# Graph-network chain on one core: loops over blocks written out in full

**Profile.** The page is one execution under the profiler, slowest core; times in us unless marked ns, Lnnn a source line. Parts: engine busy times, 40 slices in busy tenths (PEclk is TensorE's granted clock), DMA queues, the critical chain, the costliest instruction groups (busy, mean ns, idle before and its releaser), DMA issues. The chain is left out here.

```text
span 13037.4 us, 279441 instructions
## 1 busy us (share of the span) xinstructions
PE 9642.3 (74%) x80887; PEld 8501.0 (65%) x80888; DVE 7856.3 (60%) x22966; ACT 4420.7 (34%) x9661; POOL 8079.3 (62%) x8266
## 2 busy tenths in 40 slices
PE   5888888887998997888666666666666666666665
PEld 4777777775887886888455555545555554555553
DVE  6766666666766662111466666666666666666666
ACT  2444444444333320000133333333333333333333
POOL 5555555553766664444177777747777765777773
PEclk9877777778999998989655555555555555555555
DMA  4555555554665666767233433323343333333332
GB/s 136 174 167 166 167 167 168 167 163 115 191 188 161 185 171 218 250 213 251 68 96 96 96 96 96 96 60 96 96 96 96 96 77 79 96 96 96 96 96 50
DMA packets 1402712, 1723.20 MB, mean 132 GB/s; under 512 B 392504, under 2 KB 1132979, under 8 KB 1400986
## 3 DMA queue, kind: packets, MB, share of 16 engines
q1 hardware_dynamic: 753754, 705.87, 18.2%
q10 hardware_dynamic: 384064, 707.19, 16.8%
q0 software_dynamic: 263424, 292.78, 12.1%
HBM read 1347.67 MB, written 357.22 MB: 131 GB/s over the span
## 5 line engine op out<-in xcount | busy, mean ns | idle before, releaser
L2085 POOL DMA_INDIRECT rows<-gat_table,wgt x2457 | 2338.0, 952 | 1309.1 <-issue 747.8
L2085 POOL DMA_INDIRECT Y<-gat_table,wgt x2394 | 2279.0, 952 | 729.6 <-issue 729.6
L912 POOL DMA_INDIRECT bins<-scratch,slots x1288 | 1288.3, 1000 | 1205.2 <-DVE slots L1178 423.1
L979 PE MATMUL bank<-xT 112*64 112x120 f32 (+1 forms) x12688 | 1516.3, 282 | 0.0
L924 POOL DMA_INDIRECT rows<-node_table,idx x1106 | 1132.0, 1024 | 527.7 <-issue 331.7
L979 PEld LDWEIGHTS bank<-xT 112*64 112x64 f32 (+1 forms) x12688 | 1448.1, 148 | 12.0
L2098 PE MATMUL scores<-ident,rep 128*128 128x128 f32 x2436 | 611.0, 429 | 1108.8 <-ACT rep L2181 1108.8
L2098 PE MATMUL scores<-ident,scratch 128*128 128x128 f32 x2415 | 605.6, 429 | 1020.8 <-ACT scratch L2181 1020.8
L1268 ACT ACTIVATE xT<-xT 112x256 f32<-112x256 f32 x1586 | 657.5, 415 | 2054.3 <-DVE xT L1106 1559.7
L2139 PE MATMUL bank<-sel,msg 128*72 128x32 f32 x9702 | 1308.6, 309 | 0.0
L2139 PEld LDWEIGHTS bank<-sel,msg 128*72 128x72 f32 x9702 | 1215.6, 237 | 44.5
(11 more groups left out here) (260 smaller groups left out, 19398.7 us busy)
## 6 DMA issues: line engine op xcount, KB each, us to landing
work<-in_dst_rows SPq DMA_DIRECT2D x693, 448.0 KB
xT<-bins ACTq DMA_DIRECT2D x1586, 119.0 KB
adj<-work ACTq DMA_DIRECT2D x598, 240.0 KB
work<-adj ACTq DMA_DIRECT2D x184, 780.0 KB
xT<-adj ACTq DMA_DIRECT2D x184, 780.0 KB
work<-near_table SPq DMA_DIRECT2D x988, 128.0 KB
near_table<-work SPq DMA_DIRECT2D x598, 128.0 KB
bins<-zeros ACTq DMA_DIRECT2D x46, 1547.0 KB, 8.7
```

The source lines that it names most:

```text
L912: nc.gpsimd.indirect_dma_start(bins, bass.IndirectOffsetOnAxis(slots[u % 2][:, r * G + j:r * G + j + 1], 0), binf[r][:, j, :], None).then_ ...
L979: last = nc.tensor.matmul(sums[u % SR][0:width, 0:MW], cellf[k % RR][0:SL, c, 0:width], far_hot[k % RR][0:SL, c * MW:(c + 1) * MW], start= ...
L2085: nc.gpsimd.indirect_dma_start(rows[s][:, j, :], None, gat_table, bass.IndirectOffsetOnAxis(edge_sources[:, s * G + j:s * G + j + 1], 0)). ...
```

**Starting point.**

| what | value |
|---|---|
| median of 3 runs | 13041.51 us (13038.86 to 13047.06) |
| profiled execution | 13039.16 us, span 13037.4 us |
| instructions in the span | 279441 |
| TensorE matmul busy | 9642.3 us (74%) |
| VectorE busy | 7856.3 us (60%) |
| ScalarE busy | 4420.7 us (34%) |
| GpSimd busy | 8079.3 us (62%) |
| granted TensorE clock, whole run | 0.68 of full |

**Computes.**

```python
# first layer, three times (mean passes sage0, sage1, sage2)
msg = relu(x[src] + edge_attr @ emb_ea)
agg = segment_sum(msg, dst) / maximum(segment_sum(1, dst), 1)
x = agg @ Wl + bl + x @ Wr             # relu after the first two
# second layer, twice (weighted passes gin0, gin1)
agg = segment_sum(edge_weight[:, None] * x[src], dst)
x = relu(agg @ W1.T) @ W2.T
# third layer: x[dst] * W summed by dst; fourth layer: three attention passes
```

**Patch.** The loop of `over_blocks` is replaced by writing out every block, so that block numbers, counts waited on and addresses are constants on all engines. `wait` raises `s_passed` only if a count is not a constant, and two such increments on VectorE go.

```diff
             def rest(fori):
-                with fori(1, B // UB) as it:
-                    for u in range(UB):
-                        body(it * UB + u, u, it)
-                for b in range(UB * (B // UB), B):
+                for b in range(UB, B):
                     body(b, b % UB, b // UB)
             return rest
...
             for s, c in some:
                 engine.wait_ge(s.handle, s.at(c))
-            if some:
+            if any(not isinstance(c, int) for s, c in some):
                 engine.sem_inc(s_passed.handle, 1)
...
                         ve.wait_ge(q["ids_split"].handle, q["ids_split"].at(b + 1))
-                        ve.sem_inc(s_passed.handle, 1)
...
                         ve.wait_ge(q["bins_hot"].handle, q["bins_hot"].at(b + 1))
-                        ve.sem_inc(s_passed.handle, 1)
```

**Predicted.** TensorE was taken to bound the mean passes. From 13041 us, 107 us for their loops, 16 us for the weighted passes and 20 us for the increments were subtracted, giving 12,898 us, range 12,800 to 12,980 us.

**Effect.** Run time went down by 3.0%.

The kernel takes 12651.79 us (12644.31 to 12664.05, 8 runs) against 13040.47 us before, a ratio of 0.9702 with a 95% interval of 0.9691 to 0.9712: 389 us or 2.98% faster. The forecast was 12,898 us in a range of 12,800 to 12,980 us; the direction was right and the gain 2.7 times the forecast one.

What follows compares the result with a forecast made beforehand.

Steps and rivals of the forecast that it cites:

- the increments at 20 us: First six blocks: dropping the increment behind every constant wait speeds them a little, an estimate of 20 us.
- the first mean pass at 33 us: First mean pass: writing out the loop saves 0.07 us a piece over 36 blocks of 13 pieces, 33 us.
- the two later mean passes at 31 and 43 us: Second and third mean pass: writing out 30 blocks each saves 0.08 and 0.11 us a piece, 31 and 43 us.
- the first sum: Three mean passes: loop turns and waits on computed values cost 33, 31 and 43 us, together 107 us.
- the slower looped stretch at an equal clock: Mean passes: looped pieces take longer than written-out ones, granted clock within 0.02, so the difference is the loop's cost.
- 8 us from each weighted pass: Two weighted passes: 8 us saved in each, 16 us, as most idle time there is no loop turn.
- the wait on VectorE: Weighted pass: 66.8 us of TensorE's idle time, taken as a true wait on VectorE.
- stall on fetching the longer program: Rival: each engine stops 16 us at every sixth block of straight code, adding 448 us, near 13,346 us; slower 0.03.

**Why the prediction was right in direction and wrong in size.**

**Main cause.** The kernel got 389 us (2.98%) faster because fewer instructions stand between a semaphore's arrival and the work that waits for it, on engines that answer one another at every step, and because TensorE no longer stops at the loop turns of the mean passes. Two parts of nearly equal size add up. With the loop removed and all unused increments kept, the kernel takes 0.9857 of the time before (1.43 points, about 187 us): 116 us of it lie in the first mean pass, for the most part not assigned to an engine, and 62 us in the two later ones, nearly all at TensorE's own turns. Leaving out the increments brings the other 1.55 points, about 200 us; put back on the four engines beside TensorE they take the whole of it away again (0.9861), on TensorE alone no part that its interval shows (0.9705 against 0.9702), and on VectorE alone 1.14 points (0.9816).

**Failed: the increments at 20 us.** The forecast put them at an estimate of 20 us, as a gain of the first six blocks, "with nothing that shows it directly". They are worth about 200 us, in all blocks. With an increment behind it a wait is an instruction of its own, and the next one starts only when it has passed: in a weighted pass VectorE answered TensorE's sums 0.33 us after their end before, 0.26 us with all blocks written out and the increments put back, and 0.14 us after the change. With as many increments placed ahead of the waits, so that the next instruction can carry the wait itself, the answer took 0.14 us again, and the second mean pass took 762.8 us as without increments (762.6) and not 773.5 as with increments behind; the kernel took 0.977 of the time before and not 0.9861, with 3,750 instructions more. That an instruction which waits on several engines may get separate semaphore instructions ahead of it stands in the Trainium skill, Perfetto Trace Analysis, "Identifying Dependency Chains"; the trace agrees: after the change VectorE's second addition of a block, which waits for TensorE and for VectorE's own first one, has one semaphore instruction ahead of it (at 4804.67 us) for one of the two. The increments added 258,578 - 246,601 = 11,977 more such instructions.

**Failed: the first mean pass at 33 us.** The forecast compared the looped stretch (4.99 us a piece) with the written-out one (4.92 us) of the kernel before. Two things were wrong with that. The window of the written-out stretch, from 200 to 520 us, began 12 us ahead of the first piece that it counted; from that piece on, five blocks take 310/65 = 4.77 us a piece:

```profile
212.00:522.00 310.00, 26.81 (x65) 0.81 0.58 175
```

which gives 468 x 0.22 = 103 us for the loop, and writing out alone saved 116 us. And the written-out blocks of before carry the increments, so they are no picture of the kernel after; the same five blocks there take 294/65 = 4.52 us:

```profile
209.00:503.00 294.00, 26.81 (x65) 0.86 0.62 184
```

The pass lost 255 us in all.

**Right: the two later mean passes at 31 and 43 us.** They lost 30 and 47 us, 23 and 40 of it by writing out alone. That the first sum fits so closely is in part luck: it was meant for the loop alone, and 7 us in each pass came from the increments. TensorE's own loop is nearly all of the 23 and 40: looping on TensorE alone brought 18 and 39 us back, on VectorE alone 0 and 1 us. The clue that was read from the trace, the slower looped stretch at an equal clock, was the right one. The Trainium skill, Advanced Engine Details and Errata, "Control Flow Timing", gives about 108 ns for a compare-and-branch. The trace does not agree for TensorE: its branch back lasted 3.7 to 4.9 us at the eight turns of these two passes and 0.21 to 0.24 us in the weighted ones, and its products stopped for 2.82 and 2.58 us at one of the eight; the measurement decides.

**Mis-sized and for the wrong reason: 8 us from each weighted pass.** They lost 22 and 27 us, and about 1 us and nothing by writing out alone. Writing out did shorten TensorE's gaps in the first of them, from 78.1 to 65.3 us in all, but the same products were busy for 11.5 us longer at a granted clock of 0.96 instead of 0.98. Leaving out the increments then brought the gaps to 60.5 us and the clock to 0.99. The gap ahead of the next block's products fell from 1.86 to 1.38 us. With VectorE's increments back the pass took 609.3 instead of 587.6 us, 15.0 us of that in products at a clock of 0.97 and 6.7 us in gaps. Why the clock falls there stays open: the gaps were 1.52 to 1.56 us long with it at 0.96 and 0.97, and longer, at 1.86 us, with it at 0.98. The forecast had set the wait on VectorE aside as a true wait, and VectorE's answers were the place of the gain.

**Right: no stall on fetching the longer program.** Slower had been seen at 13,346 us if every sixth block of straight code stopped for 16 us. The instruction queues moved 10.98 and 4.75 MB after, 10.62 and 6.73 MB before, and the later mean passes run at 1.52 and 1.53 us a piece throughout. The gap of 16 us that this rival was modelled on was no such stop: TensorE waited there for a load of `adj`, for 16.1 us before and 16.0 us after.

**The clock went along, and alone it does not bring the gain of the first mean pass.** The granted clock there rose from 0.80 to 0.87 of full over the pass, and TensorE's busy time fell from 2381 to 2196 us for the same products. It is tempting to book these 185 us as the gain. But with sixteen more products in the longest idle gap of each block of the old kernel the clock rose to 0.85 as well, TensorE's own work fell by 153 us, and the pass took 2936 us instead of 2921. With the same products at another place in the block the clock was 0.86, TensorE's own work fell by 176 us, and the pass by 62 us. So a better clock with no wait shortened gave none of the 255 us or 62 of them, and how much it carries beside the shorter waits stays open. The Trainium skill, TensorE: Matmul & The Clock Gate, "What's actually happening", has the clock follow how busy the engine has been recently; the trace agrees in this pass, where products put into an idle gap raised the granted clock from 0.80 to 0.85, but a faster TensorE then only waited longer for the others.

**Open.** Of the 116 us that the loop costs in the first mean pass, TensorE's loop alone accounts for 16 and VectorE's for 31; the rest was not assigned. In the same pass VectorE's increments alone cost 85 of the 131 us that those on four engines cost; ScalarE, GpSimd and SyncE were not tried one by one. What TensorE's long branches spend their time on was not tested.

**What to carry to other kernels.**

Where engines answer one another at every step, price a wait by the time from the end of the producer to the start of the consumer, and keep separate instructions from standing behind the wait on the engine that answers, even if the engine that is busiest does not mind them. A written-out stretch beside a loop in one trace is a good measure of the loop, if the window begins and ends at the edge of a block; it is no measure of a cost that both stretches carry. At a loop turn, look up how long each engine's branch lasted and when its next instruction began: on TensorE the branch lasted 3.3 to 4.9 us in the mean passes and under 0.3 us in the weighted ones, and in the two later mean passes its turns were nearly all that the loop cost. A better clock on the bounding engine has to be shown to carry time before it is booked, and a worse one can eat what shorter gaps gave.

**What was not expected of the hardware.**

The increments cost nothing that can be told on TensorE (0.9705 against 0.9702), the busiest engine, and 1.14 points on VectorE, which is busy for 62% of the span. A branch back to a loop's start lasted 3.3 to 4.9 us on TensorE in the mean passes and 0.21 to 0.24 us in the weighted passes; VectorE went on within 0.3 us in both. Gaps of 1.38 us between the blocks of a weighted pass went with a granted clock of 0.99, gaps of 1.56 us with 0.97 and gaps of 1.86 us with 0.98, so the clock did not simply follow their length.
